# GpSimd halves the second layer's products in the edge layer of a graph network kernel, and TensorE sums four of them in place of eight

## The chip, the cores and the metric

The kernel runs on one core of a Trainium2 chip. The metric is the device time of one execution in microseconds, the median of three runs.

## The reference

A graph of 12,500 nodes with 32 features and 212,500 edges goes through two message-passing layers with a residual and a layer norm each. The change lies in the second one. For each edge it gathers the features of both ends, makes two sets of weights from the edge's ten attributes with a small network, and contracts features with weights twice. The products of the second contraction (eight inputs `u`, outputs `w`) are those that the change touches:

```python
w2 = _mlp(emb, fc2_w1, fc2_w2)
Ass, Avv = w2[:, 0:64].reshape(E, 8, 8), w2[:, 64:128].reshape(E, 8, 8)
...
vdot2 = jnp.einsum('euk,ek->eu', v_t, sh1) / SQRT3
scal = a2 * (jnp.einsum('eu,euw->ew', s_t, Ass) + jnp.einsum('eu,euw->ew', vdot2, Avv))
gates = a2 * (jnp.einsum('eu,euw->ew', s_t, Bss) + jnp.einsum('eu,euw->ew', vdot2, Bvv))
vecs = a2 * (jnp.einsum('eu,euw->ew', s_t, Csv)[:, :, None] * sh1[:, None, :] + jnp.einsum('euk,euw->ewk', v_t, Cvs))
edge_out = jnp.concatenate([jnp.tanh(scal), (vecs * jnp.tanh(gates)[:, :, None]).reshape(E, 24)], axis=1)
return jax.ops.segment_sum(edge_out * norm[:, None], edge_dst, num_segments=num_nodes)
```

## The kernel before

The edges lie in 1,664 tiles of 128, one edge to a partition. The function `edge_layer` goes over them in 208 blocks of eight tiles (`T = 8`), and each tile block is cut in two halves of four tiles (`HT = 4`). All engines run the same loop of bodies, `body(k, b, lo)` with `i = k * RING + b`, each in its own order as written, with semaphores between them; work is staggered, so that body `i` does the first contraction of block `i`, the second one of block `i - 1`, the sums of the second one of block `i - 2`, and adds the edges of block `i - 3` to the nodes.

In words, for one block. TensorE makes the weights of each tile (`tile_weights`, into `p_w`, two buffers of two tiles). VectorE multiplies them with the inputs (`multiply_a` into `prod`, 16 rows of 48 an edge; `multiply_b` into `prodb`, 8 rows of 48 and 16 more columns, which `join_b` adds to the first 16). GpSimd adds rows 8 to 15 of `prod` to rows 0 to 7 (`halve_a`, one instruction for each half of the block). TensorE sums what is left over `u` by matmuls with the identity into PSUM: `sum_a` eight for each half, `sum_b` eight for each half, of 128x192 in fp32. ScalarE copies the sums out (L1206 for `p_suma`; L1233 and L1234 for `p_sumb`, which count `sumb_read`).

The lines by which the change can be followed: L1012 is `halve_a`; L1005 is GpSimd's gather of a tile's source rows by an indirect DMA, eight a block, one between the two halvings and seven at the end of the body; L1040 and L1045 (`weigh`) and L1054 (`along`) are GpSimd's small products, all between the second halving and the seven gathers. On VectorE L1327, L1331 and L1334 are `multiply_a`, done for two tiles at a time, L1382 to L1389 `multiply_b`, L1312 `join_b`, L1348 to L1366 the five steps between the contractions (`mid_steps`), of which L1356 is the third and L1361 the fourth, and L1400 to L1412 the steps after the second contraction. In a body VectorE does tiles 0 and 1 of `prod`, two mid steps, tiles 2 and 3, the third mid step (L1356), tiles 4 and 5, the fourth mid step (L1361), tiles 6 and 7, and then the tiles of `prodb` with L1400 behind the first two. On TensorE L1074 are the weights, L1096 is `sum_a`, L1111 `sum_b`, L1128 the windows of the nodes, L1164 the destinations.

`halve_a` waits on `w_used`, which VectorE counts at each tile (L1334), and the first halving needs tiles 0 to 3, the second tiles 4 to 7. `multiply_b` of a block waits until `sum_b` of the block before has read its half of `prodb`.

## Time and profile before

| | |
|---|---|
| median of 3 runs | 7,514.64 us (7,513.11 to 7,518.49) |
| profiled execution | 7,525.19 us, span 7,523.3 us |
| busy share of the span | PE 60%, DVE 67%, ACT 37%, POOL 69% |
| mean granted TensorE clock | 0.934 |
| edge layer, first to last halving of `prod` | 3,230 to 7,438 us of the span |

In the profile PE is TensorE (PEld its weight loads), DVE VectorE, ACT ScalarE, POOL GpSimd and SP the queue of the DMA issues. The span runs from the first to the last instruction. The busy shares are means over several stages.
### The profile page before, as it was taken

The page shows a single profiled execution, that of the slowest core. Times are in us where ns is not written, and L with a number is a line of the kernel's source. Part 1 is how long each engine was busy: PE and PEld are TensorE (multiplying, and loading weights), DVE is VectorE, ACT ScalarE, POOL GpSimd, SP SyncE. Part 2 cuts the span into 40 slices and gives each one's busy share as a digit, 9 for nine tenths or more (in the row PEclk, how much of TensorE's full clock was granted, in tenths as well). Part 3 has the DMA queues.
Part 4 walks back from the last instruction along what each step waited for, and adds up shares of the span by engine and source line. Part 5 has one row for each costly group of instructions (what it writes and reads, how often), then busy time and mean ns, then how long its engine had stood idle before and what let it go on. Part 6 is the DMA issues. An engine that isn't in the chain of part 4 may idle for free. (4 is left out here: it accounts for less than half of the span.)

```text
span 7523.3 us, 139741 instructions
## 1 busy us (share of the span) xinstructions
PE 4514.2 (60%) x29672; PEld 3621.2 (48%) x29672; DVE 5049.9 (67%) x11210; ACT 2787.2 (37%) x9066; POOL 5208.8 (69%) x4791
## 2 busy tenths in 40 slices
PE   2001001001012556378888888998898888888887
PEld 2000000000002445357777777777777777777776
DVE  2000000000027666689999999999999999999997
ACT  0000000000001444235555555555555555555554
POOL 5777777777731333177877777787877778777774
PEclk9999999999976999789999999999999999999997
DMA  4333333333332111232222222222222222222221
GB/s 96 71 74 70 71 74 70 71 74 70 71 64 22 39 39 39 63 89 61 61 61 65 62 61 61 61 66 62 61 64 63 61 61 65 62 61 61 63 64 35
DMA packets 676442, 471.32 MB, mean 63 GB/s; under 512 B 432550, under 2 KB 627238, under 8 KB 674054
## 3 DMA queue, kind: packets, MB, share of 16 engines
q1 hardware_dynamic: 569656, 412.37, 21.2%
q0 software_dynamic: 106496, 56.44, 6.4%
q14 instruction: 273, 2.24, 0.1%
q8 instruction: 17, 0.28, 0.0%
HBM read 345.21 MB, written 123.17 MB: 62 GB/s over the span
## 5 line engine op out<-in xcount | busy, mean ns | idle before, releaser
L1005 POOL DMA_INDIRECT source<-table,idx_b x1664 | 1623.8, 976 | 551.5 <-issue 412.0
L218 POOL DMA_INDIRECT rows<-table,idx_b x1664 | 1595.9, 959 | 568.0 <-issue 506.8
L1012 POOL TENSOR_TENSOR prod<-prod 128x1536 f32<-128x1536 f32 x416 | 1439.6, 3460 | 436.4 <-DVE prod L1334 436.3
L1096 PE MATMUL p_suma<-prod,ident 128*128 128x192 f32 x6656 | 1334.5, 352 | 2.3 <-POOL prod L1012 2.3
L252 PE MATMUL p_hid<-emb_s,fc_s 10*32 10x512 f32 x832 | 206.9, 1052 | 1876.5 <-DMA emb_s<-in_emb 1876.5
L1074 PE MATMUL p_w<-w_part,hid 96*128 96x512 bf16 (+1 forms) x3328 | 1017.2, 368 | 474.6 <-DVE prod L1334 418.3
L1096 PEld LDWEIGHTS p_suma<-prod,ident 128*128 128x128 f32 x6656 | 1212.4, 208 | 102.4 <-issue 70.0
L325 DVE COPY asd<-rows 128x16 f32 (+1 forms) x208 | 43.8, 211 | 1811.1 <-DMA rows<-table,idx_b 1811.1
L1111 PE MATMUL p_sumb<-prodb,ident 128*128 128x192 f32 x6656 | 1199.8, 329 | 0.8 <-DVE prodb L1312 0.8
L1111 PEld LDWEIGHTS p_sumb<-prodb,ident 128*128 128x128 f32 x6656 | 1131.2, 192 | 70.2 <-DVE prodb L1312 1.1
L252 PEld LDWEIGHTS p_hid<-emb_s,fc_s 10*32 10x32 f32 x832 | 30.1, 135 | 2051.7 <-issue 2051.6
L1334 DVE TENSOR_TENSOR prod<-p_w,v 128x384 f32<-128x384 f32 x1664 | 837.1, 542 | 0.0
L1257 ACT ACTIVATE acc<-p_win,acc 32x1 f32 x1664 | 420.5, 253 | 1007.9 <-PE p_win L1128 845.9
L1074 PEld LDWEIGHTS p_w<-w_part,hid 96*128 96x128 bf16 x3328 | 322.7, 100 | 795.5 <-DVE prod L1334 598.3
L612 PE MATMUL win<-hot,z 128*34 128x128 f32 x3328 | 438.7, 290 | 311.2 <-DVE hot L644 304.1
L1327 DVE TENSOR_TENSOR prod<-p_w,s 128x512 f32<-128x512 f32 x832 | 564.0, 678 | 0.2 <-PE p_w L1074 0.2
L612 PEld LDWEIGHTS win<-hot,z 128*34 128x34 f32 x3328 | 370.7, 119 | 379.0 <-DVE hot L644 188.2
L1128 PE MATMUL p_win<-hot,z 128*32 128x128 f32 x3328 | 519.9, 308 | 7.1 <-ACT acc L1259 7.1
L594 POOL TENSOR_TENSOR z<-rows,asd 128x256 f32<-128x256 f32 x208 | 182.3, 876 | 483.6 <-PE win L612 483.6
L1215 ACT ACTIVATE absd<-iota_n,local 128x128 f32<-128x128 f32 x1664 | 506.3, 389 | 0.0
L1389 DVE TENSOR_TENSOR prodb<-p_w,vt 128x192 f32<-128x192 f32 x1664 | 503.6, 341 | 0.0
L270 ACT ACTIVATE hid<-p_hid 128x512 f32<-128x512 f32 x104 | 62.1, 597 | 1071.7 <-PE p_hid L252 1060.6
(162 smaller groups left out, 7162.3 us busy)
## 6 DMA issues: line engine op xcount, KB each, us to landing
dst_row<-local_d SPq DMA_DIRECT2D x208, 512.0 KB
hid<-hid_d SPq DMA_DIRECT2D x208, 384.0 KB
hid_d<-high SPq DMA_DIRECT2D x312, 128.0 KB
nodes<-parts_d SPq DMA_DIRECT2D x1664, 24.0 KB
spill<-rows SPq DMA_DIRECT2D x208, 136.0 KB, 1.8
rows<-spill SPq DMA_DIRECT2D x208, 136.0 KB, 2.1
rows<-table,idx_b POOLq DMA_INDIRECT x1664, 2.4
hid_d<-middle SPq DMA_DIRECT2D x208, 128.0 KB
```

The costliest lines, as they stand in the source:

```text
L218: pool.indirect_dma_start(rows[:, b, t], None, table, bass.IndirectOffsetOnAxis(ap=idx_b[:, b, t, 0:1], axis=0)).then_inc(rows_landed[b], 16)
L612: mm = pe.matmul(win[b % 2][h][0:R0, (t % HALF) * P:(t % HALF + 1) * P], z[:, b, t], hot[:, b, t], start=True, stop=True)
L1005: pool.indirect_dma_start(source[:, b, t], None, table1, bass.IndirectOffsetOnAxis(ap=idx_b[:, b, t, 0:1], axis=0)).then_inc(source_landed ...
L1012: pool.tensor_tensor(prod[:, h, :, 0:8, :], prod[:, h, :, 0:8, :], prod[:, h, :, 8:16, :], ALU.add).then_inc(halved_a, 1)
L1074: pe.matmul(p_w[t // 2 % 2][:, t % 2, 0:cols.stop - cols.start], hid[:, (b - net) % RING, t // HT, net, t % HT * P:(t % HT + 1) * P], w_pa ...
L1096: mm = pe.matmul(p_suma[:, h * HT * OA:(h + 1) * HT * OA], ident[:], prod[:, h, :, u, :], start=(u == 0), stop=(u == 7))
L1111: mm = pe.matmul(p_sumb[:, h * HT * OB:(h + 1) * HT * OB], ident[:], prodb[:, h, :, u, 0:OB], start=(u == 0), stop=(u == 7))
L1128: mm = pe.matmul(p_win[0:F, (t % HT) * P:(t % HT + 1) * P], z[:, (b - 3) % 2, t], hot[:, (b - 3) % 2, t], start=True, stop=True)
L1215: act.activation(absd[:, t], iota_n[:], ACT.Abs, bias=local[:, bass.ds((i - 2) * T + t, 1)]).then_inc(abs_done, 1)
L1327: dve.tensor_tensor(o[:, :, :, 0:16], pw[:, :, 0:256].rearrange("p t (u o) -> p t u o", u=16), s1[:, r, t:t + 2].unsqueeze(3).to_broadcast ...
L1334: dve.tensor_tensor(o[:, j, :, 24:48].rearrange("p u (k o) -> p u k o", k=3), pw[:, j, 384:512].rearrange("p (u o) -> p u o", u=16).unsque ...
L1389: dve.tensor_tensor(q[:, j, :, 24:48].rearrange("p u (k o) -> p u k o", k=3), pw[:, j, 320:384].rearrange("p (u o) -> p u o", u=8).unsquee ...
```

## The change

GpSimd gets a function `halve_b`, which adds rows 4 to 7 of `prodb` to rows 0 to 3 for one half of a block, 4 x 4 x 48 = 768 elements a partition, once `join_b` of that half is done. It is called twice at the head of each body, for block `i - 2`. `sum_b` then has four matmuls for each half in place of eight, and waits for `halved_b` in place of `joined_b`. The pieces of `sum_b` between the weights are cut anew: 2, 2 and 1, and 3 matmuls in place of 5, 3 and 2, and 6.

```diff
--- before.py
+++ after.py
@@ -904,7 +904,7 @@
         row_landed = [sem(f"row_landed{b}") for b in range(2)]
         nodes_landed = [sem(f"nodes_landed{b}") for b in range(RING)]
         row_abs, hot_n_done, dst_mm = sem("row_abs"), sem("hot_n_done"), sem("dst_mm")
-        halved_a, joined_b = sem("halved_a"), sem("joined_b")
+        halved_a, joined_b, halved_b = sem("halved_a"), sem("joined_b"), sem("halved_b")
         ends_split, ends_read = sem("ends_split"), sem("ends_read")
         w_mm, w_used = sem("w_mm"), sem("w_used")
         suma_mm, suma_copied, sumb_mm = sem("suma_mm"), sem("suma_copied"), sem("sumb_mm")
@@ -1012,10 +1012,19 @@
                 pool.tensor_tensor(prod[:, h, :, 0:8, :], prod[:, h, :, 0:8, :], prod[:, h, :, 8:16, :], ALU.add
                                    ).then_inc(halved_a, 1)
 
+            def halve_b(i, h):
+
+                pool.wait_ge(joined_b, 2 * i + h + 1)
+                pool.tensor_tensor(prodb[:, h, :, 0:4, 0:OB], prodb[:, h, :, 0:4, 0:OB], prodb[:, h, :, 4:8, 0:OB], ALU.add
+                                   ).then_inc(halved_b, 1)
+
             def body(k, b, lo):
                 i = k * RING + b
                 kn, bn = k + (b + 2) // RING, (b + 2) % RING
                 ahead = None if lo is None else lo + 2
+                if has(lo, 2):
+                    halve_b(i - 2, 0)
+                    halve_b(i - 2, 1)
                 if has(lo, 0):
                     halve_a(i, lo, 0)
                 if has(lo, -2):
@@ -1103,14 +1112,14 @@
                     if not has(lo, 2):
                         return
                     if us[0] == 0:
-                        pe.wait_ge(joined_b, 2 * i - 3 + h)
+                        pe.wait_ge(halved_b, 2 * i - 3 + h)
                         if past(lo, 3) and h == 0:
 
                             pe.wait_ge(sumb_read, 2 * (i - 2))
                     for u in us:
                         mm = pe.matmul(p_sumb[:, h * HT * OB:(h + 1) * HT * OB], ident[:], prodb[:, h, :, u, 0:OB],
-                                       start=(u == 0), stop=(u == 7))
-                    if us[-1] == 7:
+                                       start=(u == 0), stop=(u == 3))
+                    if us[-1] == 3:
                         mm.then_inc(sumb_mm, 1)
 
                 def windows(h):
@@ -1131,12 +1140,12 @@
 
 
                 weights(2, 3, net=0)
-                sum_b(0, range(0, 5))
+                sum_b(0, range(0, 2))
                 weights(4, 5, net=0)
-                sum_b(0, range(5, 8))
-                sum_b(1, range(0, 2))
+                sum_b(0, range(2, 4))
+                sum_b(1, range(0, 1))
                 weights(6, 7, net=0)
-                sum_b(1, range(2, 8))
+                sum_b(1, range(1, 4))
                 weights(0, 1, net=1)
                 if has(lo, -1):
                     destinations(k + (b + 1) // RING, (b + 1) % RING, i + 1, None if lo is None else lo + 1)
```

GpSimd's order in two bodies of the first round (the loop's bodies have the same order), before: from the gathers that end a body to those that end the next. L1012 is the halving of `prod`.

```order
L1005 DMA source<-table,idx_b 128x32 x7
L1012 TENSOR_TENSOR prod<-prod 128x4x384 [waits w_used]
L1005 DMA source<-table,idx_b 128x32 [waits ends_read,idx_landed5_0]
L1012 TENSOR_TENSOR prod<-prod 128x4x384 [waits w_used]
L1040 TENSOR_TENSOR wg<-th,weight_s 128x64 [waits sumb_read]
L1045 TENSOR_TENSOR z<-th,weight_s 128x8x8
L1054 TENSOR_TENSOR vr<-v,vec_s 128x384 [waits ends_split,vdot_done]
L1005 DMA source<-table,idx_b 128x32 x7
```

And of the changed kernel, whose lines are numbered a little higher from L1015 on (L1049, L1054 and L1063 are L1040, L1045 and L1054 of before):

```order
L1005 DMA source<-table,idx_b 128x32 x7
L1018 TENSOR_TENSOR prodb<-prodb 128x4x4x48 [waits joined_b] x2
L1012 TENSOR_TENSOR prod<-prod 128x4x384 [waits w_used]
L1005 DMA source<-table,idx_b 128x32 [waits ends_read,idx_landed5_0]
L1012 TENSOR_TENSOR prod<-prod 128x4x384 [waits w_used]
L1049 TENSOR_TENSOR wg<-th,weight_s 128x64 [waits sumb_read]
L1054 TENSOR_TENSOR z<-th,weight_s 128x8x8
L1063 TENSOR_TENSOR vr<-v,vec_s 128x384 [waits ends_split,vdot_done]
L1005 DMA source<-table,idx_b 128x32 x7
```

Two additions of `prodb` stand between the seven gathers and the first halving of `prod`.

TensorE's order in a body of the loop, before: the weights of tiles 2 and 3, then `sum_b` (`p_sumb`) among the weights of tiles 4 to 7, then the first weights of the second contraction (128x384).

```order
L1074 MATMUL p_w<-w_part,hid 128x512 [waits w_used] x2
L1111 MATMUL p_sumb<-prodb,ident 128x192 [waits joined_b]
L1111 MATMUL p_sumb<-prodb,ident 128x192 x4
L1074 MATMUL p_w<-w_part,hid 128x512 [waits w_used] x2
L1111 MATMUL p_sumb<-prodb,ident 128x192 x3
L1111 MATMUL p_sumb<-prodb,ident 128x192 [waits joined_b]
L1111 MATMUL p_sumb<-prodb,ident 128x192
L1074 MATMUL p_w<-w_part,hid 128x512 [waits w_used] x2
L1111 MATMUL p_sumb<-prodb,ident 128x192 x6
```

The same place in the changed kernel, where L1083 and L1120 are L1074 and L1111 of before:

```order
L1083 MATMUL p_w<-w_part,hid 128x512 [waits w_used] x2
L1120 MATMUL p_sumb<-prodb,ident 128x192 [waits halved_b]
L1120 MATMUL p_sumb<-prodb,ident 128x192
L1083 MATMUL p_w<-w_part,hid 128x512 [waits w_used] x2
L1120 MATMUL p_sumb<-prodb,ident 128x192 x2
L1120 MATMUL p_sumb<-prodb,ident 128x192 [waits halved_b]
L1083 MATMUL p_w<-w_part,hid 128x512 [waits w_used] x2
L1120 MATMUL p_sumb<-prodb,ident 128x192 x3
```

The wait of the first `p_sumb` moved from the joins of VectorE to the additions of GpSimd, at the same place ahead of the weights of tiles 4 and 5.

## Rows read from the trace of the kernel before

**Rows 1.** The page, part 1: busy us, share of the span, instructions.
```profile
PE 4514.2 (60%) x29672; PEld 3621.2 (48%) x29672; DVE 5049.9 (67%) x11210; ACT 2787.2 (37%) x9066; POOL 5208.8 (69%) x4791
```

**Rows 2.** Windows, edge layer, busy us (instructions) of PE, PEld, DVE, ACT, POOL; clock.
```profile
3230.00:7438.00 4208.00, 3750.56 (x24757) 3118.32 (x24756) 4085.82 (x8885) 2210.35 (x6978) 3337.25 (x2680) 0.93 0.26 61
```

**Rows 3.** L1012 (GpSimd's halving of prod): ns min/median/max, first and last start; its waits.
```profile
L1012 POOL TENSOR_TENSOR prod<-prod x416: 3421/3445/3504, 3230.0 to 7438.1; 128x1536 f32<-128x1536 f32 x139
...
  DVE prod L1334: 436.3, 413
```

**Rows 4.** Timeline of GpSimd, one block: start us, us, instruction, idle before.
```profile
5020.60 3.49 POOL L1012 TENSOR_TENSOR prod<-prod 128x1536 f32<-128x1536 f32 x1 [1.86 <-DVE prod L1334]
5024.24 0.97 POOL L1005 DMA_INDIRECT source<-table,idx_b  x1 [0.15 <-issue]
5026.25 3.43 POOL L1012 TENSOR_TENSOR prod<-prod 128x1536 f32<-128x1536 f32 x1 [1.04 <-DVE prod L1334]
5029.64 0.41 POOL L1040 TENSOR_TENSOR wg<-th,weight_s 128x64 f32<-128x64 f32 x1
...
5031.25 1.10 POOL L1005 DMA_INDIRECT source<-table,idx_b  x1
...
5038.97 0.96 POOL L1005 DMA_INDIRECT source<-table,idx_b  x1 [0.30 <-issue]
5040.31 3.48 POOL L1012 TENSOR_TENSOR prod<-prod 128x1536 f32<-128x1536 f32 x1 [0.39 <-DVE prod L1334]
```

**Rows 5.** Timeline of VectorE, the same block.
```profile
5020.70 0.69 DVE L1327 TENSOR_TENSOR prod<-p_w,s 128x512 f32<-128x512 f32 x1
...
5022.56 1.74 DVE L1361 TENSOR_TENSOR vt_r<-vt,vec_s 128x192 f32<-128x192 f32 x1
5024.23 0.68 DVE L1327 TENSOR_TENSOR prod<-p_w,s 128x512 f32<-128x512 f32 x1
...
5025.16 1.01 DVE L1334 TENSOR_TENSOR prod<-p_w,v 128x384 f32<-128x384 f32 x2
...
5027.70 2.20 DVE L1400 TENSOR_TENSOR msg<-cv,vec_s 128x192 f32<-128x192 f32 x1
...
5035.44 0.67 DVE L1312 TENSOR_TENSOR prodb<-prodb 128x512 f32<-128x512 f32 x1
...
5037.89 0.21 DVE L1348 TENSOR_TENSOR in_b<-suma 128x64 f32<-128x64 f32 x1
5038.03 0.34 DVE L1351 TENSOR_TENSOR vt_r<-suma,vec_s 128x192 f32<-128x192 f32 x1
...
5039.23 1.01 DVE L1334 TENSOR_TENSOR prod<-p_w,v 128x384 f32<-128x384 f32 x2
```

**Rows 6.** Timeline of TensorE, the same block; xN counts records.
```profile
5025.76 0.80 PE L1074 MATMUL p_w<-w_part,hid 96*128 96x384 bf16 x2 [1.92 <-DVE prod L1334]
...
5034.05 2.77 PE L1096 MATMUL p_suma<-prod,ident 128*128 128x192 f32 x16
...
5037.08 1.79 PE L1111 MATMUL p_sumb<-prodb,ident 128*128 128x192 f32 x10
5038.71 0.60 PE L1074 MATMUL p_w<-w_part,hid 96*128 96x512 bf16 x2
```

**Rows 7.** Other GpSimd products by line: ns min/median/max, first and last start.
```profile
L1045 POOL TENSOR_TENSOR z<-th,weight_s x208: 286/290/429, 3276.0 to 7466.3; 128x64 f32<-128x64 f32 x104
...
L1054 POOL TENSOR_TENSOR vr<-v,vec_s x208: 829/836/845, 3224.7 to 7421.6; 128x384 f32<-128x384 f32 x104
...
L594 POOL TENSOR_TENSOR z<-rows,asd x208: 606/907/1508, 2364.9 to 3095.5; 128x256 f32<-128x256 f32 x104
```

**Rows 8.** Windows around a gap of TensorE; the number after POOL's is the granted clock.
```profile
5018.00:5026.00 8.00, 4.76 (x47) 3.70 (x45) 7.84 (x16) 4.88 (x15) 5.20 (x3) 1.00 0.12 18
5026.00:5033.00 7.00, 6.87 (x34) 5.68 (x34) 7.00 (x17) 3.74 (x10) 6.29 (x6) 0.76 0.01 1
```

**Rows 9.** Timeline of ScalarE, the copy of the sums.
```profile
5036.93 0.49 ACT L1206 ACTIVATE suma<-p_suma 128x384 f32<-128x384 f32 x1 [1.03 <-PE p_suma L1096]
```

## The prediction

> **What bounds the kernel now.** I read the page first: over the whole span GpSimd is the busiest engine with 69%, VectorE has 67%, TensorE 60% [rows 1], but that averages over stages. The window over the edge layer, the stage that the change touches, shows VectorE busy for 4,086 of 4,208 us, TensorE for 3,751, GpSimd for 3,337 [rows 2]. By busy time alone VectorE is the bound and GpSimd has 871 us to spare. The reader is to see that both are misleading.
>
> The row of GpSimd's halvings of `prod` gives the pace: 416 of them, the first at 3230.0, the last at 7438.1, two a block, so one block takes (7438.1 - 3230.0 - 5.6) / 207 = 20.30 us, where 5.6 is the distance inside a pair. Idle before them is 436.3 us, 2.10 us a block [rows 3]. GpSimd's own timeline shows where those 2.10 us lie [rows 4]: first halving 5020.60 to 5024.09, one gather, then 1.04 us of waiting, second halving at 5026.25, three small operations, seven gathers of 0.95 us with 0.30 us between them, the last one over at 5039.93, 0.39 us of waiting, the next first halving at 5040.31. This block took 19.71 us, of which GpSimd was without an instruction for 1.43 us. The mean of 20.30 is longer by 0.6 us because some blocks wait more ahead of the first halving (1.86 us at 5020.60).
>
> The first wait is no slack of the sum that can be filled at will. VectorE's timeline shows that L1361, a product of two SBUF tensors, took 1.74 us from 5022.56, and ended at 5024.30, 0.21 us after the halving did; L1400 took 2.20 us from 5027.70 and ended at 5029.90, 0.22 us after the second halving. L1351, as large, took 0.34 us at 5038.03 with no halving beside it [rows 4, 5]. So a VectorE instruction that reads two SBUF tensors stands still while GpSimd halves, and 1.4 + 1.9 = 3.3 us of VectorE's busy time in each block is such standing. The chain is: first halving ends, L1361 gets through, VectorE multiplies tiles 6 and 7 (5024.23 to 5026.17), the second halving may start. GpSimd's closed chain is thus 5.65 us (5020.60 to 5026.25) + 13.68 us (5026.25 to 5039.93) = 19.33 us, against a period of 19.71 in this block. GpSimd, shown as the least busy of the three, is the one that nearly sets the pace.
>
> **The change part by part.**
> *TensorE, removed.* Eight of sixteen fp32 matmuls of `sum_b` a block. Each leaves two records; ten of them take 1.79 us, 0.163 us from one to the next [rows 6], so 16 records are 2.6 us a block. TensorE's last sum of the block (L1096, 5034.05 to 5036.82) releases the copy of `p_suma`, for which VectorE waits at times; part of the 0.6 us by which the mean exceeds the plain block lies there. It is worth at most 0.6 us a block, and only as long as nothing else holds VectorE.
>
> *GpSimd, added.* Two additions a block of 128 x 768 elements, placed between the seventh gather and the first halving, the place where GpSimd has 0.39 us to spare (1.06 us on the mean: 2.10 less 1.04). No row shows this shape. Half of the 128x1536 addition of [rows 3], 3.445 us, is 1.72 us. A line through that and the 64-element product (0.29 us, [rows 4, 7]) has a slope of 3.155 / 1472 = 2.14 ns an element and gives 0.29 + 704 x 0.00214 = 1.80 us. The rows of 48 elements are shorter than the 384 of `prod`, but the 128x384 product with runs of 16 takes 0.835 us, 2.17 ns an element, so short runs show no surcharge [rows 7]. I take 1.77 us each, 3.54 a block. The upper bound is L594, a product of another stage, 0.907 us at the median for 256 elements, 3.54 ns an element: 2.72 us each. The lower bound is the slope between the 64-element and the 384-element product, (0.836 - 0.290) / 320 = 1.71 ns: 0.29 + 704 x 0.00171 = 1.49 us each. A price near nothing is excluded by the 0.29 us of 64 elements. I stay with 1.77, since the 128x1536 addition is the nearest row in kind and in size.
> The Trainium skill, GPSIMD Engine Reference, section Elementwise side-by-side cycle accounting, gives about 2.6 cycles an element at 1.2 GHz for a two-input operation, as an estimate 1.66 us for 768 elements; by that the sum would be 45 us lower.
>
> *The wait that is moved.* `sum_b` waits for `halved_b` in place of `joined_b`. The second join ends at 5036.11 [rows 5], 3.8 us before the seventh gather does, so GpSimd never waits for the join. But TensorE, in order, now stands at the first `sum_b` from the end of weights 2 and 3 (near 5037.1, just ahead of the `sum_b` records at 5037.08) to the end of the first new addition (5039.93 + 0.15 + 1.77 = 5041.85), 4.8 us. Behind it in TensorE's queue are weights 4 and 5, and behind these VectorE's product of tiles 4 and 5, then L1361, then tiles 6 and 7, then the second halving of `prod`. From the end of the first addition: two matmuls 0.65 us, weights 0.60 [rows 6], tiles 4 and 5 about 1.9 (5020.70 to 5022.56 [rows 5]): L1361 is ready 3.2 us later. By then GpSimd has finished the second addition (1.8 us later) and is inside the first halving of `prod`, which lasts until 5.3 us. So L1361 stands as before, is through 0.2 us after the halving, and the 5.65 us between the two halvings stay as they are. TensorE's stall is hidden, by 2.1 us; were that cover gone, every microsecond late would go into the block.
>
> *The new closed chain of GpSimd.* 19.33 + 3.54 + 0.15 for the step from the last gather to an addition (as at the row of 5024.24 [rows 4]) + 0.12 for a VectorE instruction that slips in between two additions (L1356 will stand at one; the row of L1040 is 0.41 where L1045, as large, is 0.29 [rows 4, 7]) = 23.14 us. VectorE's chain from the end of the second halving to the end of the next tiles 2 and 3 is, in these rows, 5029.68 to 5040.23 = 10.6 us, while GpSimd comes to the first halving 10.25 + 0.15 + 3.54 + 0.12 = 14.1 us after that end, so VectorE gets 3.5 us of idle time and is no longer near the bound. TensorE's saved 2.6 us fall into idle time too.
> *Sum.* 23.14 - 20.30 = 2.84 us a block. 206 blocks have both kinds of addition, 2.84 x 206 = 585; the last two bodies, without `prod`, may add 4: 589 us. The profiled execution took 7,525 us with a span of 7,523; the runs' median is 7,514.6. Against the median: 7,514.6 + 589 = 8,104, said as 8,100.
>
> **The rivals.**
> *A, the forecast*: 8,100, own range 8,000 to 8,200 (the price between 1.5 and 2.0 us each gives 206 x 2 x -0.27 = -111 and +95).
> *B, the 1.04 us stall closes.* If VectorE got L1361 in between the second addition and the first halving, the second halving would follow on the gather, and a block would be 1.0 us shorter: 8,100 - 206 = 7,890. For it: L1400 shows that VectorE gets the turn between two GpSimd instructions. Against: L1361 is ready 1.4 us too late (3.2 against 1.8).
> *C, the addition at the price of L594*: 0.95 us more each, 1.9 a block, 8,100 + 391 = 8,490. For it: only that row's shape is as unusual; against: its shortest is 0.606 us, 2.4 ns an element, so part of its median is waiting [rows 7].
> *D, TensorE's clock.* After the 1.92 us gap before 5025.76 the granted clock was 0.76 over 5026 to 5033 [rows 6, 8]. The new wait makes a gap of some 5 us in each block. If the 1.2 GHz level holds only for the first matmuls that follow, the 2.1 us of cover absorb it (the 1.25 us of matmuls ahead of tiles 4 and 5 double to 2.5). If it holds through the sums as well, TensorE becomes the bound: from the weights at 5025.76 to the end of the last sum at 5036.82 it worked for 7.24 us at 0.76 and 3.82 us at full clock, 9.3 us at full clock, so 18.6 us at 1.2 GHz; with the copy of `p_suma` 0.49 [rows 9], VectorE's 2.35 from 5037.89 to 5040.24 and the 5.65 between the halvings a block takes 27.1 us, 7,515 + 206 x 6.8 = 8,915. With half of the sums slow it is 8,500.
> The Trainium skill, TensorE: Matmul & The Clock Gate, The HAM clock gate, says that idleness drops the clock to 1.2 GHz and sustained activity gives it back; by that rule the first of these holds, the part right after the gap is slow and the sums are not, which is the hidden case, 8,100; the clock of 1.00 from 5033 on [rows 8] agrees.
> *E, faster.* If an addition cost less than 0.2 us, both would fit into the 0.39 us ahead of the first halving, and the 2.6 us off TensorE could take back the 0.6 us by which the mean block exceeds the plain one: 7,515 - 124 = 7,390. It turns at about 0.5 us an addition (the mean wait of 1.06), a third of what any row allows.
>
> **How the numbers follow.** A 65%, B 10%, C 10%, D 10%, E 3%, and 2% for no change (the price at the turning point). The time is A's, 8,100. The range from 7,890 to 8,490 takes in A, B and C, whose far ends are the bounds of price and stall. Faster by over 0.2% (about what a measurement here can tell from no change) 3%, within it 2%, slower 95%.
>
> **What the profile after would show.** A block of about 23.1 us from first halving to first halving; two GpSimd rows of 128x768 at 1.77 us, directly behind the seventh gather; TensorE waiting some 5 us a block for the first of them; L1361 still at 1.4 us or more over its own 0.35 and the 1.04 us wait before the second halving still there; VectorE busy about 85 to 88% of the stage; TensorE's clock lower than 0.93 on the mean, without the block following it. The forecast is wrong if the price is off, if the 1.04 us closes, or if GpSimd waits for the joins or for tiles 2 and 3 ahead of the first halving of `prod`.

## The result

| | before | changed |
|---|---|---|
| median | 7,516.57 us (7,513.11 to 7,520.85, 4 runs) | 8,475.06 us (8,472.78 to 8,475.81, 4 runs) |
| ratio | | 1.1274, interval [1.1255, 1.1294] |
| span of the profiled execution | 7,523.3 us | 8,470.9 us |
| mean granted TensorE clock | 0.934 | 0.879 |

The change costs 958 us, 12.7%. The forecast was slower, 8,100 us, in a range up to 8,490. The direction held, and the size was 1.6 times the forecast 583.

The same parts of the profile as before, of the changed kernel. The page's first part (busy us, share, instructions), which answers to [rows 1]:

```profile
PE 4423.2 (52%) x26344; PEld 3329.5 (39%) x26344; DVE 6036.5 (71%) x11210; ACT 2782.1 (33%) x9066; POOL 5939.7 (70%) x5207
```

The window over its edge layer (PE, PEld, DVE, ACT, POOL busy us, clock), which answers to [rows 2]:

```profile
3230.00:8390.00 5160.00, 3661.98 (x21436) 2828.46 (x21436) 5071.35 (x8883) 2204.31 (x6978) 4054.90 (x3092) 0.84 0.21 50
```

The halvings of `prod` (ns min/median/max, first and last start) and the idle time before them, which answer to [rows 3], and the new additions with who waited for them:

```profile
L1012 POOL TENSOR_TENSOR prod<-prod x416: 3411/3431/3492, 3222.0 to 8386.1; 128x1536 f32<-128x1536 f32 x139
...
  DVE prod L1343: 662.7, 244
```

```profile
L1018 POOL TENSOR_TENSOR prodb<-prodb x416: 1793/1819/1915, 3257.3 to 8409.5; 128x768 f32<-128x768 f32 x139
...
  PE p_sumb L1120: 1085.4, 206
```

By their busy time in these windows GpSimd has got 718 us more, VectorE 986 more, though no instruction was added on VectorE. A block takes (8386.1 - 3222.0 - 5.6) / 207 = 24.92 us in place of 20.30, where 5.6 is again the distance inside the last pair. The new additions take 1.82 us each. To see where VectorE's 986 us come from, one goes to a line that did not change. This is VectorE's third mid step (L1356 of before, L1365 now), first of before, then of the changed kernel:

```profile
L1356 DVE TENSOR_TENSOR vt<-vt_r,suma x208: 335/343/358, 3245.0 to 7448.4; 128x192 f32<-128x192 f32 x104
```

```profile
L1365 DVE TENSOR_TENSOR vt<-vt_r,suma x208: 340/6952/7029, 3236.6 to 8398.2; 128x192 f32<-128x192 f32 x104
```

The same 192 elements took 0.34 us at the median and take 6.95. One block of GpSimd's timeline, which answers to [rows 4] (start us, us, instruction, idle before):

```profile
5529.76 0.95 POOL L1005 DMA_INDIRECT source<-table,idx_b  x1 [0.30 <-issue]
5530.73 3.58 POOL L1018 TENSOR_TENSOR prodb<-prodb 128x768 f32<-128x768 f32 x2
5534.28 3.41 POOL L1012 TENSOR_TENSOR prod<-prod 128x1536 f32<-128x1536 f32 x1
5537.85 0.97 POOL L1005 DMA_INDIRECT source<-table,idx_b  x1 [0.16 <-issue]
5541.98 3.44 POOL L1012 TENSOR_TENSOR prod<-prod 128x1536 f32<-128x1536 f32 x1 [3.16 <-DVE prod L1343]
5545.38 0.41 POOL L1049 TENSOR_TENSOR wg<-th,weight_s 128x64 f32<-128x64 f32 x1
```

And VectorE in the same block, which answers to [rows 5]:

```profile
5530.02 1.01 DVE L1343 TENSOR_TENSOR prod<-p_w,v 128x384 f32<-128x384 f32 x2
5530.95 6.96 DVE L1365 TENSOR_TENSOR vt<-vt_r,suma 128x192 f32<-128x192 f32 x1
5537.84 0.68 DVE L1336 TENSOR_TENSOR prod<-p_w,s 128x512 f32<-128x512 f32 x1
...
5539.70 0.34 DVE L1370 TENSOR_TENSOR vt_r<-vt,vec_s 128x192 f32<-128x192 f32 x1
...
5540.90 1.00 DVE L1343 TENSOR_TENSOR prod<-p_w,v 128x384 f32<-128x384 f32 x2
...
5543.43 2.21 DVE L1409 TENSOR_TENSOR msg<-cv,vec_s 128x192 f32<-128x192 f32 x1
```

The reader is to see the times together. VectorE is through with tiles 2 and 3 and issues L1365 at 5530.95, 0.22 us after GpSimd began the first of three instructions that follow each other without a gap: the two additions (one row, x2, 3.58 us) and the first halving of `prod`. L1365 is over at 5537.91, 0.22 us after the end of the third. Only then do tiles 4 and 5, the fourth mid step (L1370, which no longer stands: 0.34 us) and tiles 6 and 7 follow, 4.1 us, and the second halving waits 3.16 us for them where it waited 1.04. From first to second halving it is 7.70 us in place of 5.65.

TensorE in that time, from an earlier block, which answers to [rows 6]:

```profile
5507.57 1.64 PE L1120 MATMUL p_sumb<-prodb,ident 128*128 128x192 f32 x4 [5.61 <-POOL prodb L1018]
5509.00 1.06 PE L1083 MATMUL p_w<-w_part,hid 96*128 96x512 bf16 x2
5509.86 2.13 PE L1120 MATMUL p_sumb<-prodb,ident 128*128 128x192 f32 x6
```

It waited 5.61 us for the first addition here (1085.4 us over 206 blocks in the row of L1018, 5.3 on the mean), and what follows runs slowly: two weights take 1.06 us where they took 0.60.

Of the 207 periods between first halvings 131 lie near 25.0 us, 37 near 23 and 36 near 27.5 (from the whole timeline). In the periods of 25 and 23 us it is the third mid step that stands. In those near 27.5 it is an earlier one, the first (L1357) in 32 of the 36 and the second (L1360) in 4; tiles 2 and 3 then come late, the first halving waits for them and ends the series, and the next period is one of 23 us. The rows show one of the 4: L1360 stands for 4.42 us, and the first halving waits 2.16.

```profile
5505.60 3.65 POOL L1018 TENSOR_TENSOR prodb<-prodb 128x768 f32<-128x768 f32 x2
5511.41 3.48 POOL L1012 TENSOR_TENSOR prod<-prod 128x1536 f32<-128x1536 f32 x1 [2.16 <-DVE prod L1343]
...
5517.05 3.43 POOL L1012 TENSOR_TENSOR prod<-prod 128x1536 f32<-128x1536 f32 x1 [1.04 <-DVE prod L1343]
```

```profile
5505.05 4.42 DVE L1360 TENSOR_TENSOR vt_r<-suma,vec_s 128x192 f32<-128x192 f32 x1
...
5511.25 0.34 DVE L1365 TENSOR_TENSOR vt<-vt_r,suma 128x192 f32<-128x192 f32 x1
```

The first mid step over the whole run, ns min/median/max:

```profile
L1357 DVE TENSOR_TENSOR in_b<-suma x208: 202/210/4368, 3234.3 to 8397.6; 128x64 f32<-128x64 f32 x104
```

### The profile page after: what moved, and what is told of

Its sections match the earlier page's. It is cut to its first block and busy times, and to the rows that moved or that the text cites. A ratio compares the mean times of both kernels' runs of the same rounds, so it can differ in the third digit from the quotient of the medians.

```text
span 8470.9 us, 133801 instructions
## 1 busy us (share of the span) xinstructions
PE 4423.2 (52%) x26344; PEld 3329.5 (39%) x26344; DVE 6036.5 (71%) x11210; ACT 2782.1 (33%) x9066; POOL 5939.7 (70%) x5207
## 5 line engine op out<-in xcount | busy, mean ns | idle before, releaser
L1012 POOL TENSOR_TENSOR prod<-prod 128x1536 f32<-128x1536 f32 x416 | 1427.6, 3432 | 662.7 <-DVE prod L1343 662.7
L1120 PE MATMUL p_sumb<-prodb,ident 128*128 128x192 f32 x3328 | 1020.5, 461 | 1085.4 <-POOL prodb L1018 1085.4
L1120 PEld LDWEIGHTS p_sumb<-prodb,ident 128*128 128x128 f32 x3328 | 885.7, 286 | 1315.2 <-issue 664.7
L1083 PE MATMUL p_w<-w_part,hid 96*128 96x512 bf16 (+1 forms) x3328 | 1153.9, 408 | 433.6 <-DVE prod L1343 329.2
L1105 PE MATMUL p_suma<-prod,ident 128*128 128x192 f32 x6656 | 1267.6, 340 | 3.8 <-POOL prod L1012 3.8
L1105 PEld LDWEIGHTS p_suma<-prod,ident 128*128 128x128 f32 x6656 | 1144.7, 198 | 81.7 <-issue 55.0
L1365 DVE TENSOR_TENSOR vt<-vt_r,suma 128x192 f32<-128x192 f32 x208 | 1171.4, 5632 | 0.0
L1018 POOL TENSOR_TENSOR prodb<-prodb 128x768 f32<-128x768 f32 x416 | 748.3, 1821 | 14.4 <-DVE prodb L1321 11.0
L1083 PEld LDWEIGHTS p_w<-w_part,hid 96*128 96x128 bf16 x3328 | 357.8, 109 | 847.2 <-DVE prod L1343 552.9
L1242 ACT ACTIVATE th<-p_sumb 128x128 f32<-128x128 f32 x208 | 57.6, 277 | 1453.9 <-PE p_sumb L1120 1452.5
L594 POOL TENSOR_TENSOR z<-rows,asd 128x256 f32<-128x256 f32 x208 | 184.1, 885 | 480.8 <-PE win L612 480.8
```

The source lines that it names most:

```text
L1012: pool.tensor_tensor(prod[:, h, :, 0:8, :], prod[:, h, :, 0:8, :], prod[:, h, :, 8:16, :], ALU.add).then_inc(halved_a, 1)
L1018: pool.tensor_tensor(prodb[:, h, :, 0:4, 0:OB], prodb[:, h, :, 0:4, 0:OB], prodb[:, h, :, 4:8, 0:OB], ALU.add).then_inc(halved_b, 1)
L1083: pe.matmul(p_w[t // 2 % 2][:, t % 2, 0:cols.stop - cols.start], hid[:, (b - net) % RING, t // HT, net, t % HT * P:(t % HT + 1) * P], w_pa ...
L1105: mm = pe.matmul(p_suma[:, h * HT * OA:(h + 1) * HT * OA], ident[:], prod[:, h, :, u, :], start=(u == 0), stop=(u == 7))
L1120: mm = pe.matmul(p_sumb[:, h * HT * OB:(h + 1) * HT * OB], ident[:], prodb[:, h, :, u, 0:OB], start=(u == 0), stop=(u == 3))
L1365: dve.tensor_tensor(vt[:].rearrange("p t k o -> p t (k o)"), vt_r[:].rearrange("p t k o -> p t (k o)"), sa[:, :, 24:48], ALU.add).then_inc ...
```

## The experiments

Two theories were set against each other. Theory 1: VectorE's instructions that read two SBUF tensors stand until GpSimd's series of SBUF instructions is over, not for one of them. Theory 2: the time is TensorE's wait for the first addition, with tiles 4 and 5 queued behind it. Experiments 1 to 6 and the last one were run once each. They are read beside the kernel before on the same chip (7,523 to 7,525 us; 7,502 us beside experiments 9 and 10), and their differences of hundreds of us are far above the 20 us over which eight runs of that kernel spread.

**1. The additions without TensorE's part.** `spare` adds the same 768 elements into scratch at the same place; TensorE waits for the joins and sums eight as before. `multiply_b` also waits for the additions before it overwrites `prodb`, which cost VectorE no wait in the trace.

```diff
+            def spare(i, lo, h):
+                if past(lo, 3):
+                    pool.wait_ge(spared, 2 * i + h - 1)
+                pool.wait_ge(joined_b, 2 * i + h + 1)
+                o = extra[:] if h == 0 else w_f[:, 0:4 * HT * OB].rearrange("p (t u o) -> p t u o", t=HT, u=4)
+                pool.tensor_tensor(o, prodb[:, h, :, 0:4, 0:OB], prodb[:, h, :, 4:8, 0:OB], ALU.add).then_inc(spared, 1)
...
+                if has(lo, 2):
+                    spare(i - 2, lo, 0)
+                    spare(i - 2, lo, 1)
```

> The kernel before with GpSimd's two additions of 768 elements alone, at the same place, written to scratch that nobody reads; TensorE waits for the joins and sums all eight as before. Theory 1 (L1356, the third mid step, stands through three GpSimd instructions): nearly all of the loss is here, 8,400 to 8,500 us, L1356 near 7 us. Theory 2 (TensorE's wait for the addition is what lengthens the block): that wait is gone, a block takes 19.33 + 3.64 + 0.3 = 23.3 us, 8,130 us.

Measured: 8,499.9 us. The third mid step:

```profile
L1371 DVE TENSOR_TENSOR vt<-vt_r,suma x208: 341/6930/6999, 3247.0 to 8425.9; 128x192 f32<-128x192 f32 x104
```

All of the loss is there without any wait of TensorE for an addition. Theory 2 falls; the changed kernel, with TensorE's half, is 25 us faster than this.

**2. A no-operation between GpSimd's instructions.** One `pool.nop(nofuse=True)` ahead of each addition and each halving.

> The changed kernel with a separate no-operation of GpSimd's queue between each wait and its addition, for both additions of prodb and both halvings of prod (as the small product L1040 of before has one, after which L1400 got its turn). Theory 1: VectorE's two-SBUF instruction L1365 stands 6.9 us because GpSimd's three instructions follow each other without a gap, and a gap lets VectorE in: L1365 stands at most 1.8 us, the first to the second halving of prod is 5.7 us again, a block takes 23.2 us, the kernel about 8,120 us. Theory 2: the time is TensorE's wait for the first addition, which holds tiles 4 and 5: nothing changes, 8,475 us. Theory 1b, the port is kept by GpSimd whatever stands between: 8,475 us and L1365 still 6.9 us.

Measured: 8,496.2 us; the third mid step stood 6.96 us at the median. Of the expectation theory 1b held so far as it speaks of a no-operation: it is no gap. In its timeline the halving still starts 0.05 us before the second addition is over (5551.26 against 5547.73 + 3.58):

```profile
5547.73 3.58 POOL L1020 TENSOR_TENSOR prodb<-prodb 128x768 f32<-128x768 f32 x2
5551.26 3.42 POOL L1013 TENSOR_TENSOR prod<-prod 128x1536 f32<-128x1536 f32 x1
```

**3. GpSimd waits for its own addition to end** (and a no-operation, which by experiment 2 changes nothing).

```diff
             def halve_b(i, h):
+                if h:
+                    pool.wait_ge(halved_b, 2 * i + 1)
+                    pool.nop(nofuse=True)
...
                     halve_b(i - 2, 1)
+                if has(lo, 2):
+                    pool.wait_ge(halved_b, 2 * (i - 1))
+                    pool.nop(nofuse=True)
```

> The changed kernel in which GpSimd waits for the end of its own first addition before it starts the second, and for the end of the second before the first halving of prod. In the run with no-operations between them the next instruction still started 0.05 us before the one before it had ended, and L1365 stood 6.96 us as before. If VectorE gets its turn only when GpSimd has nothing running, this gives it the turn twice: L1365 stands 1.8 us at most, first to second halving 5.6 us, block 23.2 us, about 8,120 us. If GpSimd keeps the port over the whole series for another reason, 8,475 us plus the two waits, 8,530 us.

Measured: 8,143.5 us. The third mid step, and GpSimd's series with its two gaps of 0.21 us:

```profile
L1371 DVE TENSOR_TENSOR vt<-vt_r,suma x208: 339/1809/1847, 3243.9 to 8069.9; 128x192 f32<-128x192 f32 x104
```

```profile
5016.10 1.82 POOL L1021 TENSOR_TENSOR prodb<-prodb 128x768 f32<-128x768 f32 x1
5018.13 1.81 POOL L1021 TENSOR_TENSOR prodb<-prodb 128x768 f32<-128x768 f32 x1 [0.21 <-POOL prodb L1021]
5020.15 3.43 POOL L1012 TENSOR_TENSOR prod<-prod 128x1536 f32<-128x1536 f32 x1 [0.21 <-POOL prodb L1021]
...
5025.74 3.44 POOL L1012 TENSOR_TENSOR prod<-prod 128x1536 f32<-128x1536 f32 x1 [1.05 <-DVE prod L1349]
```

Two gaps of a fifth of a microsecond take 332 us off the changed kernel's time. VectorE gets its turn after one addition, and first to second halving is 5.59 us again.

**4. The three mid steps read PSUM.** The sums are taken from `p_suma` for one operand, so that no first, second or third mid step reads two sums from SBUF; TensorE waits for them before it writes there again.

```diff
-                sa = suma[:, b % 2]
+                sa, sp_ = suma_v, suma[:, b % 2]
...
-                    dve.tensor_tensor(in_b[:, :, 0:8], sa[:, :, 0:8], sa[:, :, 16:24], ALU.add).then_inc(mid_step, 1)
+                    dve.tensor_tensor(in_b[:, :, 0:8], sp_[:, :, 0:8], sa[:, :, 16:24], ALU.add).then_inc(mid_step, 1)
...
                             pe.wait_ge(suma_copied, i)
+                            pe.wait_ge(mid_step, 5 * i - 2)
```

> The changed kernel, in which the first three mid steps of VectorE read one of their operands from p_suma in PSUM in place of its copy in SBUF, so that none has two SBUF operands of its tiles (the second step still multiplies by the direction in SBUF). Theory 1: the third step takes 0.35 us whatever GpSimd does, VectorE goes on to tiles 4 and 5 as soon as TensorE has their weights, L1370 stands until the first halving of prod is over, first to second halving 5.7 us, block 23.2 us, 8,110 us. Theory 2: TensorE's wait is unchanged, 8,475 us.

Measured: 8,050.5 us, with GpSimd's series left as it is. 204 of 207 blocks take about 22.9 us. Its VectorE after the third mid step:

```profile
5531.74 0.35 DVE L1366 TENSOR_TENSOR vt<-vt_r,p_suma 128x192 f32<-128x192 f32 x1
5535.99 0.69 DVE L1337 TENSOR_TENSOR prod<-p_w,s 128x512 f32<-128x512 f32 x1 [3.91 <-PE p_w L1083]
...
5537.86 0.84 DVE L1371 TENSOR_TENSOR vt_r<-vt,vec_s 128x192 f32<-128x192 f32 x1
```

The third step takes 0.35 us under the additions, VectorE then waits 3.91 us for the weights (hidden, as forecast), and the fourth step stands only 0.5 us. TensorE's granted clock was 0.50 from 5533.4 to 5536.0, right after its wait. This kernel is the one that the prediction described, at 22.84 us a block for the forecast 23.14.

**5. The additions apart from each other.** They stand among the last three gathers, for the block whose joins are just done.

```diff
+                    gather(kn, bn, i + 2, ahead, range(1, T - 2))
+                if has(lo, 1):
+                    halve_b(i - 1, 0)
+                if has(lo, -2):
+                    gather(kn, bn, i + 2, ahead, range(T - 2, T - 1))
+                if has(lo, 1):
+                    halve_b(i - 1, 1)
+                if has(lo, -2):
+                    gather(kn, bn, i + 2, ahead, range(T - 1, T))
```

> The changed kernel with the two additions moved ahead of the sixth... seventh gather, one gather between them and one behind them, for the block whose joins have just been done. Theory 1: no GpSimd instruction that holds the port follows another one directly, VectorE's third mid step stands 1.8 us at most or not at all, first to second halving 5.7 us, block 23.3 us at most, 8,130 us; should GpSimd come to the additions before the joins, it waits there, and the time is up to 8,250 us. Theory 2: TensorE's wait ends 2 to 3 us earlier, the same 8,130 us; what tells them apart here is whether the duration of the third mid step falls from 6.9 us.

Measured: 8,084.0 us; the third mid step takes 1.13 us at the median. The first mid step stands too, 1.43 us at the median, for the first addition alone, and the third for the second alone. A gather behind an addition is gap enough.

**6. The fourth mid step moved as well.** Experiment 4, and `[[one, two], [three], [], [four, five]]` for the order of the mid steps, so that tiles 6 and 7 come ahead of the fourth.

> The changed kernel with both: the first three mid steps of VectorE read p_suma in PSUM (alone 8,050 us), and the fourth (L1370) stands behind the product of tiles 6 and 7 in place of ahead of it. By the theory of the port the second halving then waits for nothing but tiles 6 and 7, which are ready 0.9 us after the first halving at the latest, so the 1.04 us wait before the second halving closes: block 22.84 - 1.0 = 21.8 us, 8,050 - 206 = 7,845 us. If the wait before the second halving had another cause than L1370: 8,050 us.

Measured: 8,018.8 us, a miss: only 32 us, the second halving still waits 1.12 us at the median, 0.90 on the mean. VectorE waited 354 us for weights in the window 4000 to 6000 (146 times, at most 4.0), so here TensorE holds it. The records of `sum_b` show why: 328 ns in the kernel before, 463 ns in the changed kernel and in experiment 4, 471 here, since they come right after the 5 us in which TensorE stood still. The rows are of the kernel before and of the changed one.

```profile
L1111 PE MATMUL p_sumb<-prodb,ident 128*128 128x192 f32 x3140 | 564.8, 328 | 0.0
```

```profile
L1120 PE MATMUL p_sumb<-prodb,ident 128*128 128x192 f32 x1280 | 395.2, 463 | 424.8 <-POOL prodb L1018 424.8
```

**7. TensorE's part alone**, on the kernel before (rows 4 to 7 of `prodb` are left out of the sum), with the pieces cut as in the change.

```diff
-                                       start=(u == 0), stop=(u == 7))
+                                       start=(u == 0), stop=(u == 3))
```

> The kernel before with TensorE's part of the change alone: four matmuls for each half in place of eight, waiting for the joins, and no addition on GpSimd; rows 4 to 7 of prodb are left out of the sum. It says what TensorE's relief is worth by itself. If GpSimd's chain of 19.33 us sets the plain block and TensorE only the slower ones, the mean block falls from 20.30 to 19.7 us at best: 7,390 to 7,450 us. If TensorE's time were the bound, 2.6 us a block would come off: 6,980 us. If it is worth nothing: 7,515 us.

Measured: 7,603.5 us, ratio 1.0114 [1.0089, 1.0140], slower, outside what was expected. Eight matmuls less a block, and 1.1% more time. The windows over the same stretch, first before, then this kernel:

```profile
4000.00:6000.00 2000.00, 1786.19 (x11791) 1485.74 (x11789) 1940.66 (x4221) 1054.74 (x3338) 1585.46 (x1276) 0.93 0.27 62
```

```profile
4000.00:6000.00 2000.00, 1671.72 (x10005) 1282.86 (x10004) 1909.29 (x4132) 1032.26 (x3267) 1553.12 (x1249) 0.85 0.26 61
```

TensorE's granted clock is 0.85 in place of 0.93. Of 207 blocks 98 take near 19.5 to 19.7 us, as 148 did before, and 49 take 22.5 to 24, where 19 did before; in four of these that were read the granted clock is 0.81 to 0.86. That the clock is the cause was not shown by a run of its own; that the relief is worth nothing was.

**8. The fourth mid step moved, on the kernel before.** The order of experiment 6 alone.

> The kernel before with one edit that has nothing to do with the additions: the fourth mid step (L1361, which stands 1.4 us until the first halving is over) is put behind the product of tiles 6 and 7. By the theory of the port the second halving then follows on the gather, GpSimd's closed chain falls from 19.33 to 18.3 us, and the wait passes to TensorE, which is busy 18.0 us of a block: a block of 18.5 to 19.5 us, 7,140 to 7,350 us. If the 1.04 us wait had another cause: 7,515 us.

Measured: 7,554.0 us, ratio 1.0039 [1.0025, 1.0054], a miss on the slow side. The 1.04 us wait before the second halving did close (4.63 us from first to second halving), and nothing was gained. The timelines of GpSimd and VectorE say why:

```profile
4998.02 3.45 POOL L1012 TENSOR_TENSOR prod<-prod 128x1536 f32<-128x1536 f32 x1
5001.43 0.29 POOL L1040 TENSOR_TENSOR wg<-th,weight_s 128x64 f32<-128x64 f32 x1
...
5001.93 0.83 POOL L1054 TENSOR_TENSOR vr<-v,vec_s 128x384 f32<-128x384 f32 x1
...
5013.53 3.49 POOL L1012 TENSOR_TENSOR prod<-prod 128x1536 f32<-128x1536 f32 x1 [2.08 <-DVE prod L1334]
...
5018.14 3.46 POOL L1012 TENSOR_TENSOR prod<-prod 128x1536 f32<-128x1536 f32 x1
```

```profile
4999.22 3.76 DVE L1400 TENSOR_TENSOR msg<-cv,vec_s 128x192 f32<-128x192 f32 x1
```

The second halving now follows the gather at once, the three small products follow it without a gap, and L1400, issued at 4999.22, stands until 5002.98, 0.22 us after the end of the fourth instruction: 3.76 us in place of 2.20. What L1361 no longer stands (1.4 us), L1400 does (1.6), and now it is the first halving that waits, 2.07 us at the median.

**9. and 10. L1400 reads PSUM**, alone and with the order of experiment 8, on the kernel before:

```diff
-                    dve.tensor_tensor(msg[:], cv[:, r, :, 0:8].unsqueeze(2).to_broadcast([P, T, 3, 8]),
+                    dve.tensor_tensor(msg[:], sumb_v[:, :, 16:24].unsqueeze(2).to_broadcast([P, T, 3, 8]),
...
+                            pe.wait_ge(msg_step, 2 * i - 5)
```

> The kernel before, in which L1400 (it stood 1.85 us of its 2.20 in each block, through the second halving of prod) reads the sums in PSUM in place of their copy in SBUF; TensorE waits for it before it overwrites them. If the block of before is a ring through both engines (halving, L1361, tiles 6 and 7, halving, L1400, the rest of VectorE's block), the ring loses 1.85 us and GpSimd's own chain of 19.33 us is what is left: L1400 0.35 us, plain block 19.4 to 19.5 us in place of 19.71, and the slower blocks are mostly gone, so the mean falls from 20.30 to about 19.5 to 19.9 us, 7,350 to 7,440 us. If TensorE's lower clock after its gaps sets the slower blocks by itself: 7,480 to 7,520 us.

> The kernel before with both edits on VectorE: L1400 reads PSUM, and the fourth mid step stands behind tiles 6 and 7. The latter alone gave 7,554 us, since L1400 then stood 3.76 us, through the second halving and the three small products. With both, neither stands: VectorE needs 16.5 us a block, GpSimd's chain 18.3 us, TensorE about 18 us of work. Block 18.5 to 19.3 us, 7,140 to 7,310 us. If standing on the port were not what tied the engines together: 7,500 to 7,554 us.

Measured: alone 7,480.2 us, ratio 0.9977 [0.9965, 0.9990], which misses the 7,350 to 7,440 us of the ring and lies where the other branch put it. L1400 does take 0.34 us. But the first halving now follows the last gather directly (0.02 us at the median), and the block is 19.8 us at the median: GpSimd's own chain, its 1.04 us wait included, has become the bound, and in the block from 5003.79 to 5023.59 two of its gathers took 1.44 and 1.09 us in place of 1.10 and 0.95. So this run alone does not decide between the ring and the branch on the clock.

Both together 7,143.0 us, ratio 0.9521 [0.9505, 0.9536], within what was expected and faster than both kernels of the study. 182 of 207 blocks take 18.25 to 18.75 us.

```profile
4000.00:6000.00 2000.00, 1843.25 (x12956) 1528.19 (x12954) 1989.79 (x4643) 1159.77 (x3670) 1719.20 (x1404) 1.00 0.28 68
```

GpSimd's chain without its wait is 18.3 us, and TensorE, whose longest wait for VectorE fell from 2.6 to 1.3 us, keeps the full clock (1.00). The standing is not gone, though. It passed on to the next VectorE instruction that reads two SBUF tensors, L1406 (L1405 of before, 0.34 us there), which now stands through the rest of the second halving and the three small products:

```profile
L1406 DVE TENSOR_TENSOR msg<-msg,cv x208: 350/2190/2632, 3268.2 to 7087.5; 128x192 f32<-128x192 f32 x104
```

VectorE stands about 1.9 us a block in this kernel, in place of 3.3.

**11. and 12. Both halves of the change on that kernel**: TensorE's part alone (rows left out as in 7), and the whole change with the additions apart as in 5.

> The kernel of 7,143 us (before with L1400 reading PSUM and the fourth mid step behind tiles 6 and 7) with TensorE's part of the change alone: four matmuls for each half, no addition; rows 4 to 7 of prodb are left out of the sum. In that kernel a block takes 18.5 us, GpSimd's chain is 18.3 of it and TensorE is busy for 92% at the full clock. If GpSimd's chain is the bound, TensorE's 2.6 us are worth nothing: 7,120 to 7,160 us. If its clock falls as it did in the first run of this kind (0.93 to 0.85, 7,603 us against 7,523), 7,200 to 7,300 us. If TensorE were the bound: 6,900 us or less, where GpSimd then stops it.

> The change in its best place on the kernel of 7,143 us: both edits on VectorE, and GpSimd's two additions apart among the last gathers. What is left of the cost should be GpSimd's time alone: 18.3 + 2 x 1.83 + 0.3 = 22.3 us a block, 7,143 + 206 x 3.8 = 7,925 us. If VectorE or TensorE still held it, as the changed kernel with the additions apart (23.0 us a block): 8,080 us.

Measured: TensorE's part 7,183.7 us, ratio to the kernel before 0.9546 [0.9530, 0.9562], against 0.9521 without it: nothing gained, between the two branches expected, and the clock again lower (0.97 against 1.00 over the same window). The whole change 7,779.8 us, below both branches: 21.56 us a block, GpSimd without a wait:

```profile
5011.43 1.82 POOL L1018 TENSOR_TENSOR prodb<-prodb 128x768 f32<-128x768 f32 x1
5013.41 1.05 POOL L1005 DMA_INDIRECT source<-table,idx_b  x1 [0.16 <-issue]
5014.47 1.83 POOL L1018 TENSOR_TENSOR prodb<-prodb 128x768 f32<-128x768 f32 x1
...
5017.45 3.46 POOL L1012 TENSOR_TENSOR prod<-prod 128x1536 f32<-128x1536 f32 x1
5021.07 0.97 POOL L1005 DMA_INDIRECT source<-table,idx_b  x1 [0.16 <-issue]
5022.06 3.46 POOL L1012 TENSOR_TENSOR prod<-prod 128x1536 f32<-128x1536 f32 x1
```

In the best place that was tried the change costs 21.56 - 18.51 = 3.05 us a block, and 637 us between the two kernels, which is GpSimd's 3.65 us of additions less the waits and gaps that they fill. Here VectorE stands as well (L1420, the L1405 of before, 2.65 us at the median), but nothing of GpSimd's waits for it. In the changed kernel it cost 4.62 us a block, since there GpSimd did wait.

## Why the prediction was right in its direction and short in its size

**The price of an addition** held: 1.77 us forecast, 1.82 measured, inside 1.49 to 2.72. The line through the 64-element and the 1536-element rows had given 1.80. Rival C, the price of L594, fell; that its 8,490 us lies near the measured 8,475 is chance, and so it is luck that the stated range, whose upper end is that rival's, holds the result. The forecast's own range of 8,000 to 8,200 does not. The 1.66 us estimated from the Trainium skill, GPSIMD Engine Reference, section Elementwise side-by-side cycle accounting, is 9% below the measured 1.82.

**The wait of TensorE** was there, 5.3 us on the mean against the forecast 4.8, and it was hidden, as experiment 1 (without it, no faster) and experiment 4 show. Its cover was overstated: 0.5 us of the forecast 2.1 in experiment 4, since tiles 4 and 5 began 2.7 us after the end of the first addition (near 5533.3, to 5535.99) and not 1.25. The matmuls between ran at the 1.2 GHz level (granted clock 0.50 from 5533.4 to 5536.0). In experiment 6 that cover was gone, and TensorE held the block.

**The step that failed** is the term of 0.12 us "for a VectorE instruction that slips in between two additions (L1356 will stand at one)". It stood at two additions and the first halving of `prod`, 6.95 us. The prediction read from L1400, which got its turn ahead of L1040, that VectorE gets one between any two GpSimd instructions. With the turn denied, tiles 4 to 7 wait for the end of the first halving of `prod`, and the 5.65 us between the halvings become 7.70 or more, while the first halving also waits in the blocks where the first or the second mid step stands. It was 24.92 us a block for 23.14, 1.78 x 207 = 368 us, and 8,104 + 368 is 8,472 against 8,475 measured. Experiments 3 to 5 took this standing away in three ways (waits, operands, place) and came to 8,050 to 8,143, in the forecast's own range of 8,000 to 8,200. With the step failed the 1.4 us that the fourth mid step was to stand and the 1.04 us wait before the second halving, both forecast to stay; the one went to nothing, the other became 3.17 us at the median.

The Trainium skill, SBUF — State Buffer, section SBUF: two separate sides, says that a VectorE instruction with two SBUF inputs and a GpSimd instruction that reads SBUF take the shared ports as a lock, each for its whole instruction, and the other blocks fully. By that rule and a fair turn L1365 would have stood for one addition, 1.8 us, which is what experiment 3 shows (1.81); in the changed kernel the lock was in effect held over three instructions (6.95), so here the measurement goes beyond the rule. The Trainium skill, GPSIMD Engine Reference, section Instruction dispatch, says that one of GpSimd's cores starts its share of the next instruction as soon as it has finished that of the last. The trace agrees in that the next one starts 0.03 to 0.05 us before the end of the last; that this is what keeps VectorE out fits experiments 2 and 3, and is not shown directly.

**What bounds the kernel before** was read half right. GpSimd had next to no room, but its chain of 19.33 us alone did not set the plain block of 19.7. The rows of that block close to a ring through both engines, in which VectorE is never idle: first halving with L1361 3.70 us, tiles 6 and 7 1.87, 0.08 to the second halving, that with L1400 3.65, the rest of VectorE's block until tiles 2 and 3 10.34, 0.07 to the next first halving, 19.71 us [rows 4, 5]. Ring and chain lie close together, and each holds the block when the other is shortened: closing GpSimd's 1.04 us wait alone gained nothing (experiment 8, the first halving waits for VectorE), freeing L1400 alone 0.2% (9, the first halving mostly waits for nothing), both 4.8% (10).

**TensorE's relief** was called worth at most 0.6 us a block; it was worth less than nothing by itself (7 and 11). The rival on its clock was right that the clock would fall, 0.93 to 0.84 over the edge layer, and wrong that this would set the time of the changed kernel, in whose freed form (experiment 4) 204 of 207 blocks take the same time at a clock of 0.86. That its case with half of the sums slow gave 8,500 us, near the measured 8,475, is chance too: the last 16 records of the sums of `prod` ran as fast in the changed kernel as before (2.77 us from 5524.75, as in [rows 6]), and experiments 3 to 5 came down to 8,050 to 8,143 us with the clock as low, 0.885 to 0.888 on the mean against 0.879. The clock of 1.00 from 5033 on that the prediction takes from [rows 8] stands not there but in this row of the kernel before:

```profile
5033.00:5040.00 7.00, 7.00 (x45) 6.23 (x43) 7.00 (x18) 4.60 (x18) 5.40 (x6) 1.00 0.60 155
```

Rival B, the closing of the 1.04 us, needed more than the fourth mid step out of the way. Rival E had no ground.

## What to carry to other kernels

Before an instruction is given to GpSimd because it looks the least busy, list what VectorE will want to read from two SBUF tensors while GpSimd's whole series runs, not one instruction, and ask what is queued behind that. An instruction whose duration is many times that of its like (1.74 and 2.20 us against 0.35) is a wait booked as work. Before one such is moved, look which comes next: here the standing passed from L1361 to L1400, and from L1400 to L1405. In these runs it was cheaper to let it read one operand from PSUM, or to put it beside DMA issues, than to relieve another engine. Freeing an engine that is not the bound can make it slower: eight matmuls less a block cost 1.1% here, with TensorE's clock at 0.85 in place of 0.93.

## What was not expected of the hardware

When VectorE gets its turn followed a pattern in the blocks that were read, and its cause stays open. It got it 0.22 us after the end of an instruction for which GpSimd had waited on a semaphore (L1400 in the kernel before, after the halving with the 1.04 us wait; the row of L1040 then reads 0.41 us and not 0.29), and it did not get it between instructions that GpSimd had reached without a wait: three in a row in the changed kernel (6.95 us), four in experiment 8 (3.76 us, from within the first). A no-operation changed nothing; a real wait of 0.21 us did, and so did a gather behind the instruction. No run tried what GpSimd has to be doing in that gap.

To be issued first was not enough either. In the changed kernel 23 VectorE instructions that read two SBUF tensors were issued up to 0.67 us before the first addition began, most of them while the last gather ran, and all stood through both additions (3.7 to 4.5 us), L1360 at 5505.05 above among them; 16 were issued 0.67 to 0.96 us before it, and none stood. In the kernel before, where GpSimd waited ahead of the first halving, 204 of the third mid step (L1356) were issued 0.1 to 0.2 us before that halving, and none stood (0.34 us). So where GpSimd comes to an SBUF instruction straight from a gather, VectorE is kept out from about 0.67 us before its row begins.
